# Transformer block pair on one core: the low part of the turned attention rows made from an SBUF copy by GpSimd, and another GpSimd order where the experts begin

## The edit

ScalarE, having rounded the transposed rows from PAS into TH, copies them once more, unrounded, into OH2 in SBUF. GpSimd then subtracts TH from OH2 to get TL, for sequence 1 and later; VectorE does it from PSUM only for sequence 0. TensorE's projection waits for the second copy instead of for TH and TL, and VectorE overwrites OH2 only after TL is done. In group 3 ScalarE takes the split ahead of `u_copy`. GpSimd's subtraction stands behind the causal select of group 3. Where the experts start, GpSimd's order is: low parts of units 0 and 1, the reciprocal root, unit 2, the three last stages of `down_rest`, units 3 and 4.

```diff
@@ GpSimd
+            def lo_sequence(b):
+                pool.wait_ge(t_raw, b)
+                g.tensor_tensor(TL, OH2[:, :], TH, ALU.subtract).then_inc(t_lo, 1)
...
                     causal_select(b, gr)
+                    if gr == 3 and before(b + 2):
+                        lo_sequence(b + 2)
...
             low_parts(0, 0)
+            lo_sequence(1)
             sequence(0, 0, False)
...
-            low_hidden(0, 0)
+            units(0, range(2), False)
+            rstd_chunk(1)
+            units(0, range(2, 3), False)
             for k in range(7, len(DOWN_STAGES)):
                 down_rest(k)
-            rstd_chunk(1)
-            units(0, range(1, AHEAD), False)
+            units(0, range(3, AHEAD), False)
@@ ScalarE
                 s.activation(TH, PAS, ACT.Copy).then_inc(t_hi, 1)
+                if not begins(b):
+                    s.activation(OH2[:, :], PAS, ACT.Copy).then_inc(t_raw, 1)
...
+                    if gr == 3 and before(b + 2):
+                        split_sequence(b + 2)
                     if gr >= 2:
                         u_copy(b, gr - 2)
                     elif not first:
                         u_copy(b - 1, gr + 2)
                     if gr == 0 and not last:
                         high_parts(b + 1, 1 - par)
-                    if gr == 3 and before(b + 2):
-                        split_sequence(b + 2)
@@ TensorE
                     if gr == 3 and not first:
                         if before(b + 2):
-                            pe.wait_ge(t_hi, b + 3)
-                            pe.wait_ge(t_lo, b + 3)
+                            pe.wait_ge(t_raw, b + 2)
                         project_o(b - 1)
@@ VectorE
             def norm_sequence(b):
-                if not begins(b):
-                    dve.wait_ge(t_tr, b)
+                if isinstance(b, int) and b == 1:
+                    dve.wait_ge(t_tr, 1)
+                elif not begins(b):
+                    dve.wait_ge(t_lo, b)
...
-            def lo_sequence(b):
-                dve.wait_ge(t_hi, b + 1)
+            def lo_first():
+                dve.wait_ge(t_hi, 1)
                 v.tensor_tensor(TL, PAS, TH, ALU.subtract).then_inc(t_lo, 1)
...
-                    if gr == 3 and before(b + 2):
-                        lo_sequence(b + 2)
...
             norm_sequence(0)
-            lo_sequence(0)
+            lo_first()
             dve.wait_ge(pos_cp, 64)
             positions(0, 0)
             norm_sequence(1)
-            lo_sequence(1)
```

More of the change, by code:

```diff
@@ L202, in two_layers @@
         ro_mm, ro_add, ro_tanh, ro_tr, ro_x = (sem(n) for n in ("ro_mm", "ro_add", "ro_tanh", "ro_tr", "ro_x"))
-        t_norm, t_tr, t_hi, t_lo, v_mm, v_cp = (sem(n) for n in ("t_norm", "t_tr", "t_hi", "t_lo", "v_mm", "v_cp"))
+        t_norm, t_tr, t_hi, t_raw, t_lo, v_mm, v_cp = (
+            sem(n) for n in ("t_norm", "t_tr", "t_hi", "t_raw", "t_lo", "v_mm", "v_cp"))
         zeroed, k_ones, pos_cp = sem("zeroed"), sem("k_ones"), sem("pos_cp")
```

## The computation

```python
def _L1_attn_ref(x, Wq, Wk, Wv, Wo):
    q = split_heads(x @ Wq) + pos[None, None]
    k = split_heads(x @ Wk) + pos[None, None]
    v = split_heads(x @ Wv)
    scores = jnp.einsum('bhqd,bhkd->bhqk', q, k) * DIM_K ** (-0.5)
    scores = jnp.where(causal_mask[None, None], m_inf, scores)
    attn = jax.nn.softmax(scores, axis=-1)
    out = jnp.einsum('bhqk,bhkd->bhqd', attn, v)
    return out.transpose(0, 2, 1, 3).reshape(B, S, E) @ Wo
...
def body(acc, ws):
    wg, wu, wdn, cw = ws
    hmid = jax.nn.silu(x @ wg) * (x @ wu)
    return (acc + cw[:, None] * (hmid @ wdn), None)
x = x + _L1_attn_ref(_layernorm(x, axis=-1), ...)
x = x + _L1_ffn_ref(_layernorm(x, axis=-1), ...)
```

## Where the time went without the edit

| | before |
|---|---|
| median of 3 runs | 994.91 us (994.48 to 995.52) |
| profiled execution | 995.45 us, span 993.7 us |
| PE busy | 906.9 us (91%) |
| DVE busy | 781.4 us (79%) |
| ACT busy | 528.8 us (53%) |
| POOL busy | 563.9 us (57%) |

### Profiler output for the unedited kernel

The page is one execution under the profiler, slowest core; times in us unless marked ns, Lnnn a source line. Parts: engine busy times, 40 slices in busy tenths (PEclk is TensorE's granted clock), DMA queues, the critical chain, the costliest instruction groups (busy, mean ns, idle before and its releaser), DMA issues.

```text
span 993.7 us, 19846 instructions
## 1 busy us (share of the span) xinstructions
PE 906.9 (91%) x5339; PEld 705.2 (71%) x5339; DVE 781.4 (79%) x1754; ACT 528.8 (53%) x878; POOL 563.9 (57%) x649
## 2 busy tenths in 40 slices
PE   3787399898998899999999999999999999999998
PEld 2664266666666666677887887887887887887886
DVE  5886488787887787688879879879779789888664
ACT  0353155454555455765665665664565565565554
POOL 5220544445444354775756756766667657666665
PEclk9999689999999999999999999999999999999999
DMA  9100133223223222233443433433334433434441
GB/s 353 55 0 1 16 50 50 43 43 47 41 43 45 35 42 43 71 117 102 138 128 109 138 126 111 134 125 115 122 127 127 130 113 120 146 112 122 143 128 63
DMA packets 65744, 93.76 MB, mean 94 GB/s; under 512 B 11229, under 2 KB 30825, under 8 KB 65417
## 3 DMA queue, kind: packets, MB, share of 16 engines
q1 hardware_dynamic: 65672, 93.00, 34.1%
HBM read 77.15 MB, written 3.15 MB: 81 GB/s over the span
## 4 chain that ended last, share of the span: by engine, by line
PE 71%; DVE 13%; issue 7%; POOL 4%; ACT 3%; DMA 1%; DVEq 1%; SPq 1%; POOLq 0%; ACTq 0%
PE PS L806 5%; PE PS L807 5%; PE PS L808 5%; PE PT L806 5%; PE PT L808 5%; PE PT L807 5%; PE PB L1197 4%; PE PB L1198 4%; PE PB L1200 4%; PE PS L971 4%; PE PT L994 3%; PE PB L1009 3%; PE PT L996 3%; DVE BUF L1728 3%; PE PB L1023 2%
## 5 line engine op out<-in xcount | busy, mean ns | idle before, releaser
L1728 DVE TENSOR_TENSOR BUF<-PS,CWB 128x512 f32<-128x512 f32 x256 | 175.3, 685 | 78.4 <-ACT PS L739 70.8
L739 ACT ACTIVATE PS<-PS 128x512 f32<-128x512 f32 x256 | 149.0, 582 | 104.1 <-PE PS L808 103.1
L1424 DVE TENSOR_REDUCE MX<-PS 128x2 f32<-128x512 f32 (+1 forms) x192 | 129.9, 685 | 19.6 <-PE PS L973 10.9
L1736 DVE TENSOR_TENSOR BUF<-BUF,PT 128x512 f32<-128x512 f32 x192 | 132.0, 687 | 9.8
L655 ACT ACTIVATE BUF<-PT 128x1536 f32<-128x1536 f32 x64 | 93.0, 1453 | 58.7 <-PE PT L996 58.3
L534 POOL TENSOR_TENSOR WL<-BUF,WH 128x512 fp32r<-128x512 f32 x64 | 83.1, 1298 | 64.1 <-ACT WH L749 64.0
L806 PE MATMUL PS<-YHI,GUH 128*128 (+1 forms) x264 | 104.1, 394 | 7.0 <-DVE BUF L1736 6.9
L534 POOL TENSOR_TENSOR PRX<-BUF,PRX 128x512 fp32r<-128x512 f32 x64 | 83.1, 1299 | 44.8 <-ACT PRX L749 44.4
L534 POOL TENSOR_TENSOR HID<-VP,HID 128x512 fp32r<-128x512 f32 x64 | 82.9, 1296 | 42.3 <-ACT HID L749 41.4
L534 POOL TENSOR_TENSOR PRY<-BUF,PRY 128x512 fp32r<-128x512 f32 x64 | 83.1, 1299 | 39.8 <-ACT PRY L749 39.8
L807 PE MATMUL PS<-YLO,GUH 128*128 (+1 forms) x264 | 103.5, 392 | 0.0
(11 more groups left out here) (346 smaller groups left out, 2273.3 us busy)
## 6 DMA issues: line engine op xcount, KB each, us to landing
CWB<-CWD SPq DMA_DIRECT2D x512, 128.0 KB, 2.8
YLO<-HL SPq DMA_DIRECT2D x96, 48.0 KB
YLO<-YHI SPq DMA_DIRECT2D x96, 48.0 KB
GUW<-gu SPq DMA_DIRECT2D x1, 4224.0 KB, 16.6
WD<-wd SPq DMA_DIRECT2D x1, 2112.0 KB, 21.7
X<-x SPq DMA_DIRECT2D x4, 512.0 KB, 5.8
out<-X SPq DMA_DIRECT2D x8, 256.0 KB, 2.9
YHI<-HL SPq DMA_DIRECT2D x32, 48.0 KB
```

What stands on the lines that cost most here:

```text
L739: s.activation(EG[u % 3], EG[u % 3], ACT.Silu).then_inc(e_silu, 1)
L1424: v.tensor_reduce(MX[:, col:col + 512 // k], PS[:, bank * 512:(bank + 1) * 512].rearrange("p (j k) -> p j k", k=k), AX.X, ALU.max).then_in ...
L1728: v.tensor_tensor(SIL[u % 2], EG[u % 3], CW[u % SLOTS], ALU.mult).then_inc(e_act, 1)
L1736: v.tensor_tensor(PRF[u % 4], SIL[u % 2], EU[u % 3], ALU.mult).then_inc(e_prod, 1)
```

## Measured

Change in run time: +3.2%.

The changed kernel takes 1026.42 us (median of 4 runs, 1026.13 to 1028.67) where the kernel before takes 994.72 us beside it: a ratio of 1.0322, with a 95% interval from 1.0304 to 1.034. It is 31.7 us slower. The forecast was slower, 1009 us, in a range from 999 to 1020.

The account below looks back on a forecast made before the run. TensorE was taken to set the pace in the third attention stage. New wait 35 us against 19.0 removed gives 16; 16 - 2 (slack) - 2.3 (transition) + 2 (clock) is about 14 us slower: 1009 us, range 999 to 1020.

Parts of the forecast that it names:

- The old wait goes: Third attention stage, before the output projection: TensorE's wait of 19.0 us in 13 waits, 1.46 us each, is taken away.
- The new wait, about 2.5 us in 14 sequences, 35 us: At the q and k products TensorE waits for GpSimd's low part, 35 us in all against 19.0 us removed: 16 us longer.
- 2 us taken off for slack of TensorE behind the wait: Behind the new q and k wait TensorE has little slack to swallow it; 2 us were taken off the loss.
- "An estimated 2 us" for a clock lowered somewhat more often: Longer TensorE pauses may lower the granted clock somewhat more often, adding an estimated 2 us.
- The transition: Start of the experts: down-weight stages move behind three low parts and the reciprocal root, removing most of a 2.3 us TensorE wait.
- 16 - 2 - 2.3 = 11.7 us: Forecast terms without the clock: 16 us longer waiting, 2 us off for slack, 2.3 us off at the experts' start.

## Review

### Why the kernel became slower, and where the forecast fell short

**The main cause.** GpSimd's subtraction of the low part was put behind the causal select of the same group. The select waits for the exponential, the exponential for the transposed scores, and TensorE needs the low part for the q and k products 1.2 us after those scores. TensorE therefore waited 35.3 us in 14 sequences, 2.5 to 2.6 us each, and behind 13 of these 14 pauses it ran for a while at the lower granted clock (0.5, which is 1.2 GHz). With nothing moved but the subtraction, to the front of the select, the kernel took 969.46 us instead of 1026.42 us.

**The account.** The measured change is split into differences of medians, with the kernel before at 994.7 us in both comparisons; that they add up follows from how they are formed:

| step | us |
|---|---|
| all that the change saves, with the subtraction in front of the select: 994.73 to 969.46 | -25.3 |
| the new wait at full clock (subtraction behind the select, pauses filled with unused matmuls): 969.46 to 1006.12 | +36.7 |
| the lower clock behind the pauses (without the filling): 1006.12 to 1026.42 | +20.3 |
| sum | +31.7 |

Of the 25.3 us, the new order at the experts is 2.4 us, measured alone in the kernel before (992.33 us). The rest, 22.9 us, is the wait ahead of the output projection (19.0 us before, 1.0 us after) and the two low-clock stretches that the kernel before has and the kernel with the subtraction in front lacks; these two were not timed apart. The size of the clock's step has a second witness: in a kernel with the subtraction between the two halves of the select, a regular sequence with a low-clock stretch took 19.8 us and one without 18.3 us, 1.5 us apart; for 13 stretches that is 20 us.

**The old wait goes: right, and worth somewhat more.** The forecast took 19.0 us off for the wait ahead of the projection; 18.0 us of waiting went, and with the low-clock stretches of the kernel before it was worth 22.9 us. ScalarE's two copies ended 0.5 us before TensorE reached the projection.

**The new wait, about 2.5 us in 14 sequences, 35 us: right.** It was summed from the exponential 1.45, marker 0.2, select 1.23 and subtraction 0.74. The trace has 2.57 us in a regular sequence and 35.3 us in all. With half of the select taken out of the chain the wait was 1.98 us, so the chain is the one that was summed.

**2 us taken off for slack of TensorE behind the wait: wrong, though small.** At full clock the wait cost 2.62 us per regular sequence where the trace books 2.57, and 36.7 us in all where the forecast reckoned 33. Nothing of it was swallowed.

**"An estimated 2 us" for a clock lowered somewhat more often: this is the term that failed.** It cost 20.3 us, the difference between the changed kernel and one with the same delay whose pauses were filled. The forecast named no row for its 2 us. The kernel before showed only 2 such stretches in this stage, behind 13 waits that mostly last 1.4 us, and this rarity does not carry over to waits of 2.6 us: with pauses of 1.9 to 1.98 us (half of the select taken out of the chain) the clock fell behind 10 of 14, with pauses of 2.5 to 2.6 us behind 13 of 14. The rows of the kernel before had the warning in them. Its two waits of 1.9 us, which end at 324.48 and 382.45, were both followed by a low-clock stretch, the first by a window at 0.63 and by matmuls of 0.84 us where 0.56 us are usual. An estimate from that window, made with hindsight: 4.4 us at 0.63 are 1.6 us lost, and 14 times that with 16 - 2.3 for wait and transition is about 36 us, within 5 us of the 31.7. It supposes that every longer wait meets a stretch, which the kernel before could not show.

The Trainium skill, in "TensorE: Matmul & The Clock Gate", section "HAM oscillation — how this bites in real kernels", describes a loop in which TensorE waits for a DMA once in each tile, falls to the low clock every time and pays for the return every time. The trace agrees in kind, with GpSimd in the DMA's place: 13 of the changed kernel's 14 waits have a stretch at 0.5 behind them.

**The transition: right.** The forecast took 2.3 us off; the order alone gave 2.4 us.

**What decided the size.** Wait and transition alone would have been a loss of about 11 us (1006.12 against 994.73); the clock nearly tripled it to 31.7 us. The forecast's 16 - 2 - 2.3 = 11.7 us for the same two parts came so near partly by luck: the new wait cost 3.7 us more than reckoned and the removal of the old one gave 3.9 us more.

### What to carry to other kernels

When an engine takes over a small operation, price not the operation but the place it gets in that engine's order: what stands ahead of it, and what that waits for. Here 0.73 us of work, ready to start 4.9 us earlier, was the difference between 969.46 and 1026.42 us. And a wait of TensorE that recurs in a loop is priced twice, once as idle time and once as slower matmuls behind it: here 36.7 and 20.3 us. Look in the trace for the longest pauses there are and at the granted clock behind each before the second price is called small.

### What the runs showed of the hardware that was not expected

The granted clock did not fall by a fixed rule on the length of the pause. In the profiled execution of the kernel before it stayed at 1.00 behind all 11 pauses of 1.4 us and fell behind both of 1.9 us. In that of the kernel with nothing but the new order at the experts, whose attention is the same, it stayed at 1.00 behind both of 1.9 us and fell behind one of 1.4 us. With half of the select taken out of the chain it fell behind 10 of 14 pauses of 1.9 to 1.98 us (periods of 19.8 and 18.3 us side by side), and in the changed kernel behind 13 of 14 of 2.5 to 2.6 us. So longer pauses met a low-clock stretch more often, but pauses of the same length in the same code met one in one execution and not in another. What decides beside the length stays open.

Twenty matmuls whose results nobody reads, 2.36 us in each pause, kept the clock at 1.00 and brought the kernel from 1026.42 to 1006.12 us, although they did no useful work and the needed ones started no earlier behind the exponential (3.81 us, against 3.77 us without them).
